# A layer norm, attention and mixture-of-experts layer: order of the first product's blocks, an early gather of half the next down weights, and the place of a permutation

**Profile.** The page is one execution under the profiler, slowest core; times in us unless marked ns, Lnnn a source line. Parts: engine busy times, 40 slices in busy tenths (PEclk is TensorE's granted clock), DMA queues, the critical chain, the costliest instruction groups (busy, mean ns, idle before and its releaser), DMA issues.

```text
span 2992.7 us, 32172 instructions; the slowest of 8 cores (2953.0 to 2992.7 us)
## 1 busy us (share of the span) xinstructions
PE 2596.6 (87%) x12219; PEld 1169.3 (39%) x12451; DVE 1177.0 (39%) x1209; ACT 250.8 (8%) x291; POOL 503.7 (17%) x380
## 2 busy tenths in 40 slices
PE   3799695998799999999788798867769895999999
PEld 1345242443344444444333333323324342444444
DVE  0354200112012113333555555645646572444555
ACT  0244300010000000000000000000000000000000
POOL 1000000002100000000234223423423450111110
PEclk7899897999899999999899778989889997999999
DMA  9975989963235437655999989798996647777776
GB/s 176 191 208 173 178 153 162 196 152 57 43 120 127 120 85 141 132 111 110 192 188 187 193 166 188 160 193 178 195 175 151 147 113 273 219 226 244 222 223 211
DMA packets 418327, 499.41 MB, mean 167 GB/s; under 512 B 319344, under 2 KB 360448, under 8 KB 397952
## 3 DMA queue, kind: packets, MB, share of 16 engines
q0 software_dynamic: 72272, 217.76, 38.3%
q1 hardware_dynamic: 292864, 141.16, 22.7%
q10 hardware_dynamic: 53040, 138.43, 14.1%
HBM read 1222.49 MB, written 141.60 MB: 456 GB/s over the span
## 4 chain that ended last, share of the span: by engine, by line
PE 66%; DMA 19%; SPq 4%; issue 3%; another core or an unknown queue 3%; DVE 3%; POOL 1%; DVEq 0%; POOLq 0%
PE psA L389 16%; PE psB L363 13%; PE psA L363 13%; DMA dn<-w_down,didx 9%; PE psB L411 8%; PE psA L435 7%; PE psB L449 7%; DMA gu<-w_up,gidx 4%; SPq L1090 4%; DMA hT<-hb 3%; DVE hb L701 2%; DMA rgb<-w_qkv 1%; DVE gu L728 1%; DMA dn<-w_down 1%
## 5 line engine op out<-in xcount | busy, mean ns | idle before, releaser
L389 PE MATMUL psA<-gu,tokT 128*128 128x512 bf16 x3447 | 781.7, 385 | 4.2
L411 PE MATMUL psB<-dn,hT 128*128 128x512 bf16 x1727 | 452.6, 424 | 215.8 <-DMA dn<-w_down,didx 160.2
L389 PEld LDWEIGHTS psA<-gu,tokT 128*128 128x128 bf16 x3520 | 348.5, 99 | 428.7 <-issue 57.7
L728 DVE COPY gu<-gu 128x8192 bf16 x152 | 355.3, 2341 | 262.0 <-PE psA L389 156.0
L411 PEld LDWEIGHTS psB<-dn,hT 128*128 128x128 bf16 x1760 | 185.8, 107 | 477.6 <-issue 326.3
L701 DVE TENSOR_TENSOR hb<-sil,psA 128x512 bf16<-128x512 bf16 x110 | 258.5, 2538 | 243.4 <-PE psA L389 243.4
L435 PE MATMUL psA<-xT,tokT 128*128 128x512 bf16 x1004 | 222.6, 379 | 1.1
L449 PE MATMUL psB<-vv,PT 128*128 128x512 bf16 x1003 | 222.2, 379 | 1.1
L710 DVE COPY yb<-psB 128x512 f32<-128x512 f32 x220 | 147.4, 691 | 191.1 <-PE psB L411 186.1
L1001 POOL DMA_INDIRECT gu<-w_gate,gidx x76 | 169.2, 2226 | 233.7 <-DVE gu L728 184.3
L363 PE MATMUL psA<-xT,lu 128*128 128x512 bf16 x502 | 117.5, 394 | 63.5 <-DVE ev L629 36.7
(11 more groups left out here) (157 smaller groups left out, 1462.2 us busy)
## 6 DMA issues: line engine op xcount, KB each, us to landing
y_d<-yb ACTq DMA_DIRECT2D x78, 512.0 KB
ysh_d<-yb ACTq DMA_DIRECT2D x32, 512.0 KB
pre<-x SPq DMA_DIRECT2D x16, 1024.0 KB, 5.4
ysh<-ysh_d SPq DMA_DIRECT2D x16, 1024.0 KB
out<-pre ACTq DMA_DIRECT2D x64, 256.0 KB, 10.1
lu<-w_qkv POOLq DMA_DIRECT2D x7, 2048.0 KB, 30.1
xch<-x ACTq DMA_DIRECT2D x13, 1024.0 KB, 9.4
A_d<-ev ACTq DMA_DIRECT2D x16, 512.0 KB, 7.9
```

What stands on the lines that cost most here:

```text
L389: last = te.matmul(bank(psA, 2 * part + n), tokT[i % 3][:, k * 128:(k + 1) * 128], gu[:, o:o + 512], start=(k == 0), stop=(k == 15))
L411: last = te.matmul(bank(psB, c), hT[i % 2][:, k * 128:(k + 1) * 128], dn[:, o:o + 512], start=(k == 0), stop=(k == 7))
L728: ve.tensor_copy(part_of(0, c), gu[:, bass.ds(at_slot + c * 8192, 8192)]).then_inc(s_cp, 1)
```

**Old kernel.**

| | before |
|---|---|
| median of 3 runs | 3206.26 us (3116.47 to 3416.66) |
| the profiled execution's own time | 2994.23 us |
| its span | 2992.7 us (cores 2953.0 to 2992.7) |
| granted TensorE clock, mean by core | 0.926 to 0.937 |
| PE busy | 2596.6 us, 87% |
| DVE busy | 1177.0 us, 39% |
| ACT busy | 250.8 us, 8% |
| POOL busy | 503.7 us, 17% |
| moved by DMA | 499.41 MB, mean 167 GB/s |

**Task.**

```python
xn = _layernorm(x)
# attention, one head of width 2048
q, k, v = split(xn @ w_qkv.T + b_qkv)
att = softmax(q @ k.T / sqrt(2048)) @ v @ w_out.T + b_out
# experts: 8, width 1024, two per token, and a shared one
h = rmsnorm(xn) * rms_weight
topv, topi = top_k(softmax(h @ router_w), 2)          # topv / sum(topv)
moe = sum over the two: topv * ((silu(h @ w_gate[e]) * (h @ w_up[e])) @ w_down[e])
sh = (silu(h @ sw_gate) * (h @ sw_up)) @ sw_down
out = x + att + moe + sh
```

**Modification.** The first product takes its blocks in pairs of left panels, in the order of `PAIRED`, and the loads, small products and transposes that hang on its order are moved with it. The tables and the program of the expert stage gather the first half of the next expert's down weights during the last tile of the expert before (where the next has more than one tile) into chunk 3 of the second slot, and VectorE copies it into `dn`; on every other tile that copy takes `dn` onto itself. The second gate chunk is gathered one tile later. `sil` is written permuted by ScalarE, and `hb` is written in order of addresses. `dn` lies behind `gu` as one tensor.

```diff
--- before.py
+++ after.py
@@ -37,8 +37,14 @@
     return 16 * (b // 3 + 1)
 
 
+PAIRED = ((0, 0), (0, 1), (1, 0), (1, 1), (0, 2), (1, 2), (0, 3), (1, 3),
+          (2, 0), (3, 0), (2, 1), (3, 1), (2, 2), (3, 2), (2, 3), (3, 3))
+
+
 def group(b):
 
+    if b < 16:
+        return PAIRED[b]
     return (b % 4, (b - 48) // 4) if b >= 48 else (b // 4 % 4, b % 4)
 
 
@@ -172,7 +180,8 @@
...
-        gu = at("gu", 0, [128, 2 * SLOT], BF16)
+        gu = at("gu", 0, [128, 2 * SLOT + 8 * D], BF16)
+        dn = gu[:, 2 * SLOT:2 * SLOT + 8 * D]
...
@@ -182,7 +191,6 @@
...
-        dn = at("dn", 128, [128, 8 * D], BF16)
...
@@ -302,13 +314,14 @@
...
-                q, (u, n) = b // 4, group(b)
+                u, n = group(b)
+                q = u if b < 16 else b // 4
...
-                if 0 < q < 12 and b % 4 == 0:
+                if b in (2, 8, 9) or 16 <= b < 48 and b % 4 == 0:
...
-                if b < 4:
+                if b in (1, 4, 6):
...
@@ -324,10 +337,11 @@
...
-                            last = te.matmul(tiny(m, m + 1), L[:, k * 512 + m * 128:k * 512 + (m + 1) * 128],
+                            last = te.matmul(tiny(m, m + 1), lu[b // 4 % 3][:, k * 512 + m * 128:k * 512 + (m + 1) * 128],
...
-                elif b == 12:
+                elif b == 8:
+                    te.wait_ge(s_cs2, 8 * 16)
...
@@ -400,6 +414,8 @@
...
+                        if TS < i < TL and h == 0:
+                            te.wait_ge(s_cd, i - TS)
...
@@ -598,24 +614,37 @@
...
-                    ve.tensor_scalar(fc[k][:, :], it[:, :], 2.0 + k, None, op0=ALU.is_lt)
-                    ve.tensor_scalar(fd[k][:, :], it[:, :], 2.0 + k, None, op0=ALU.is_equal)
...
+                ve.tensor_scalar(fd[0][:, :], it[:, :], 1.0, None, op0=ALU.is_equal)
...
+                    ve.tensor_scalar(fc[k][:, :], it[:, :], 1.0 + k, None, op0=ALU.is_lt)
+                    ve.tensor_scalar(fd[k][:, :], it[:, :], 1.0 + k, None, op0=ALU.is_equal)
+                ve.tensor_scalar(dv[:, :], lst[:, :], -1.0, 1.0, op0=ALU.mult, op1=ALU.add)
...
+                ve.tensor_mul(only[:, :], eq[:, :], lst[:, :])
+                ve.tensor_mul(more[:, :], eq[:, :], dv[:, :])
...
+                ve.tensor_add(fd[0][:, :], fd[0][:, :], only[:, :])
...
+                    ve.tensor_mul(fc[k][:, :], fc[k][:, :], lst[:, :])
+                ve.tensor_scalar(same[:, :], more[:, :], -1.0, 1.0, op0=ALU.mult, op1=ALU.add)
+                ve.tensor_mul(dv[:, 0:NS - 1], lst[:, 0:NS - 1], more[:, 1:NS])
+                ve.memset(dv[:, NS - 1:NS], 0.0)
...
+                ve.tensor_mul(pw[1][:, :], same[:, :], kfs[:, 296:335])
...
+                    ve.tensor_add(fd[k][:, :], fd[k][:, :], fc[k][:, :])
...
-                    ve.tensor_mul(fc[k][:, :], fc[k][:, :], lst[:, :])
...
-                    ve.tensor_add(fc[k][:, :], fc[k][:, :], fd[k][:, :])
...
-                    ve.scalar_tensor_tensor(gidx[:, c * NS:(c + 1) * NS], (eq, eq, fc[0], fc[1])[c][:, :], -OFF,
+                    ve.scalar_tensor_tensor(gidx[:, c * NS:(c + 1) * NS], (eq, fd[0], fd[1], fd[2])[c][:, :], -OFF,
...
-                    ve.scalar_tensor_tensor(didx[:, h * NS:(h + 1) * NS], eq[:, :], -OFF, rd[h][:, :],
+                for k, (valid, row) in enumerate(((only, rd[0]), (eq, rd[1]), (dv, rw[0]))):
+                    ve.scalar_tensor_tensor(didx[:, k * NS:(k + 1) * NS], valid[:, :], -OFF, row[:, :],
...
@@ -698,9 +727,17 @@
                         ve.wait_ge(s_st[1], st_need(61))
                     elif i >= 2:
                         ve.wait_ge(s_hT[i % 2], 16 * (i // 2))
-                ve.tensor_tensor(hb[i % 2][:, :].rearrange("t (j p) -> t p j", p=128)[:, 64 * n:64 * n + 64, :],
-                                 sil[:, n * 512:(n + 1) * 512].rearrange("t (p j) -> t p j", j=8),
-                                 bank(psA, 2 + n).rearrange("t (p j) -> t p j", j=8), op=ALU.mult).then_inc(s_h, 1)
+                ve.tensor_tensor(v3(hb[i % 2], 8)[:, :, 64 * n:64 * n + 64],
+                                 sil[:, n * 512:(n + 1) * 512].rearrange("t (j p) -> t j p", j=8),
+                                 bank(psA, 2 + n).rearrange("t (p j) -> t j p", j=8), op=ALU.mult).then_inc(s_h, 1)
+
+            def next_down(i, from_at):
+
+
+                ve.wait_ge(s_dh, i)
+                ve.wait_ge(s_ldn, 16 * (i - TS))
+                ve.wait_ge(s_ldd[0], 16 * (i - TS + 1))
+                ve.tensor_copy(dn[:, 0:8192], gu[:, bass.ds(from_at + (2 * SLOT - 8192), 8192)]).then_inc(s_cd, 1)
 
             def y_evac(i):
                 for c in range(4):
@@ -725,6 +762,8 @@
...
+                if c == 3 and i > TS + 1:
+                    ve.wait_ge(s_ldn, 16 * (i - 1 - TS))
...
@@ -746,6 +785,15 @@
...
+                    for reg in temporaries(first) + [reg]:
+                        ve.free_register(reg)
+                if TS < i < TL:
+                    t = i - TS
+                    first = nc.next_id()
+                    reg = ve.alloc_register(f"down_of_{i}")
+                    ve.reg_mov(reg, ((words[2 + t // 20] >> (t % 20)) & 1) * 8192)
+                    from_at = ve.snap(reg, donate=True, min_val=0, max_val=8192)
+                    next_down(i, from_at)
...
@@ -875,7 +923,8 @@
...
-                    sc.activation(sil[:, n * 512:(n + 1) * 512], bank(psA, n), AF.Silu).then_inc(s_sil, 1)
+                    sc.activation(sil[:, n * 512:(n + 1) * 512].rearrange("t (j p) -> t j p", j=8),
+                                  bank(psA, n).rearrange("t (p j) -> t j p", j=8), AF.Silu).then_inc(s_sil, 1)
...
@@ -921,9 +970,9 @@
...
-                for b in (u, u + 4, u + 8, u + 12):
+                for b in [b for b in range(16) if group(b)[1] == u]:
...
-                gp.wait_ge(s_mm, 16 * (q - 2))
+                gp.wait_ge(s_mm, {4: 32, 5: 60, 6: 64, 7: 80}[q])
...
@@ -944,20 +993,20 @@
...
                 load_r(0, 4 * k4, 4 * k4 + 4, s_p0[k4])
             load_r(1, 0, 16, s_R[1])
+            load_q(1, 1, 0, 16, s_L[1])
             load_r(2, 0, 16, s_R[2])
             load_r(3, 0, 16, s_R[3])
-            load_q(1, 1, 0, 16, s_L[1])
...
-            gp.wait_ge(s_mm, 16)
+            gp.wait_ge(s_mm, 4 * 7)
...
-            for b in range(13, NBK):
+            for b in range(11, NBK):
...
-                if b in (13, 18, 21, 24):
-                    u = {13: 0, 18: 1, 21: 2, 24: 3}[b]
+                if b in (11, 18, 21, 24):
+                    u = {11: 0, 18: 1, 21: 2, 24: 3}[b]
...
@@ -998,15 +1047,31 @@
...
+                    if c == 3 and t >= 2:
+                        gp.wait_ge(s_ldn, 16 * (t - 1))
+                        gp.wait_ge(s_cd, t - 1)
...
+            def dn_ahead(i):
+                t = i - TS
+                gp.wait_ge(s_ld[3], 16 * (t + 2))
+                if t > 0:
+                    gp.wait_ge(s_cd, t)
+                gp.wait_ge(s_cp, 4 * t + 4)
+                gp.indirect_dma_start(out=part_of(1, 3), out_offset=None, in_=wd_rows,
+                                      in_offset=bass.IndirectOffsetOnAxis(ap=didx[:, 2 * NS + t:2 * NS + t + 1],
+                                                                          axis=0),
+                                      bounds_check=top_w, oob_is_err=False).then_inc(s_ldn, 16)
+
...
-                if h == 0:
+                if h == 1:
+                    gp.wait_ge(s_dmm, 4 * i)
+                elif i in (TS, TL):
...
-                    gp.wait_ge(s_dmm, 4 * i)
+                    gp.wait_ge(s_cd, i - TS)
...
@@ -1036,17 +1101,24 @@
...
                         ahead(i + 1, c)
-                elif i == TL - 1:
+                if i == TS:
+                    dn_half(i, 0)
+                if i >= TS:
+                    dn_half(i, 1)
+                    if i < TL - 1:
+                        dn_ahead(i)
+                if i > TS:
+                    dn_half(i, 0)
+                if i == TL - 1:
...
+                    gp.wait_ge(s_ldn, 16 * (NS - 2))
+                    gp.wait_ge(s_cd, NS - 2)
...
-                if i >= TS:
-                    dn_half(i, 0)
-                    dn_half(i, 1)
...
@@ -1084,7 +1156,7 @@
...
-                sp.wait_ge(s_mm, 4 * (13 + n))
+                sp.wait_ge(s_mm, 4 * (10, 12, 14, 16)[n])
...
```

More of the change, by code:

```diff
@@ L157, in build_nc @@
         s_ldd = [S(f"dn_in{h}") for h in range(2)]
+        s_ldn = S("next_dn_in")
+        s_cd = S("dn_copied")
         s_smm = S("score_mm")
@@ L210, in build_nc @@
         gidx = small("p", "gidx", [128, 4 * NS], I32)
-        slw = small("p", "slw", [128, 2], I32)
-        didx = small("p", "didx", [128, 2 * NS], I32)
+        slw = small("p", "slw", [128, 4], I32)
+        didx = small("p", "didx", [128, 3 * NS], I32)
         sidx = small("p", "sidx", [128, NS], I32)
@@ L272, in build_nc @@
         lst = small("r", "lst", [128, NS], F32)
[L273 to L276, removed]
+        fc = [None] + [small("r", f"fc{i}", [128, NS], F32) for i in (1, 2)]
```

(56 more changed lines are left out.)

**Forecast.** It took TensorE's waits at the front and in the expert stage as the bound. Gains of 45 + 35 + 10 = 90 us of a 2993 us span, 3.0 percent, gave 3110 us from 3206; range 2960 to 3215 us.

**Effect.** Change in run time: +9.7%.

| | before | after |
|---|---|---|
| median of 10 runs each | 3177.82 us (3006.41 to 3416.66) | 3307.17 us (3241.04 to 3649.32) |
| ratio, 95% interval | 1 | 1.0966 (1.0881 to 1.1052) |
| the profiled execution's span | 2992.7 us | 3286.7 us (cores 3116.3 to 3286.7) |
| PE busy | 2596.6 us, 87% | 2590.1 us, 79% |
| DVE busy | 1177.0 us | 1076.0 us |

The kernel became 9.7 percent slower. The ratio leaves out executions in which one of the chip's two dies ran at a lower clock, while the medians of all runs, which differ by 4.1 percent, include them. TensorE does the same work and the DMAs move the same bytes in more time.

The account below looks back on a forecast made before the run.

Parts of the forecast that it names:

- I take 35 us of the 160.2: Expert stage: spreading the gathers at each change of expert cuts PE's 160.2 us wait for down weights by 35 us.
- The rival, 3280 us: Expert stage: VectorE, waiting for the extra gather, delays evacuation and chunk copies some 4 us in 38 tiles; slower, chance 0.09.
- costs nothing on the path: Expert stage: the added down-half copy, some 2.3 us a tile on VectorE, hides beside TensorE's more than 20 us.
- The permutation, 10 us: Expert stage: reading permuted brings the hb product from 2538 ns near 0.8 us, taking 10 of 43.7 us waiting.
- The front, 45 us: First two products: paired blocks cut panel waits about 16 us, token wait 25.9 us, traffic a few more; 45 us.
- the 16 us: First product: two blocks of work per arriving panel should remove about 16 us of the 25.6 us panel waits.

**Why the prediction was wrong.**

The forecast was 3110 us, 3 percent faster, from three gains: 45 us at the front, 35 us of the wait for down weights, 10 us from the permutation. The kernel took 3307 us and was 9.7 percent slower (ratio 1.0966). The main cause is in the experts' stage: TensorE's wait for down weights, which was to fall by 35 us, rose from 160.2 to 461.4 us on the slowest core. It has two parts, the early gather of half the down weights and the gate chunk gathered a tile later. Each was tried without the other on a kernel with the paired blocks and the permutation; that kernel, with neither part, is at 0.9894 (0.9816 to 0.9972) of the time before. Below, "rest" is a core's span from the first matmul of the shared expert to the end, median of the eight cores of a profiled execution: 1888 us before, 2132 after.

**The early gather and its waits.** The first down half is gathered ahead into a place that the last up chunk also uses. So GpSimd has to wait for that chunk to land, the next chunk has to wait for the copy out of it, and the tile's ordinary, mostly empty down gather stands behind both in the same program. GpSimd stood 449.8 us for that landing on the slowest core. VectorE in turn waits for the early gather before it copies the last chunk, 391 us in the median core. With the early gather whole, and the gate chunk in its old tile, the kernel took 1.0551 (1.0461 to 1.064) of the time before, 192 us more rest than the kernel with neither part. Waits alone cost some of that: with only the wait for the up chunk's landing added to the kernel before, it took 1.0204 (1.0108 to 1.03), 65 us more rest. How the remainder divides between the other waits, the copy and the bytes that are fetched early isn't shown. The bytes matter: the changed kernel with all its waits, and the gate chunk late, but no early bytes took 1.030 (1.0113 to 1.0486), and the bytes are worth the 163 us of rest from there to the change.

**The gate chunk gathered a tile later.** It brings most of the stretches in which transposing DMAs crawl. Added alone, it made packets of SyncE's queue, which holds the transposes, take 0.42 us in place of 0.023 in a window of 80 us, with 62 GB/s moved in place of 193; in such a stretch of the changed kernel a packet took 0.45 us at 58 GB/s. Alone the later chunk added 107 us to the rest (142 in the median over cores 0 to 3, 67 over cores 4 to 7), through waits for hT, the transposed activations that the down product takes, which rose from 49.9 to 252.3 us on one core. Put back in the changed kernel it took 96 us away and left 4 of 18 transposes that held the queue for over 40 us. There the price shows at another place: TensorE waited only 21 us for hT, and its wait for down weights fell from 447 to 355 us (medians). With the transposes of the experts' tiles replaced by plain copies and the gathers left as they were, the stretches were gone and the kernel ran at 0.9773 (0.9707 to 0.9839), but the copies also move in fewer and larger packets. What in the meeting of a transpose with this order of gathers makes the packets slow is open; the order, the part that the transposes or their small packets have in it, and the price are shown.

In the slow window with the later chunk alone the gathers' own queue lost as well, 3.69 MB in 80 us in place of 9.22, so the transposes don't only yield to it. The Trainium skill, DMA: Bandwidth & Descriptors, Rules for kernel authors, asks for transposes from different queues to be serialized and says that a transpose next to ordinary DMAs needs nothing. For the outputs no run here speaks against it; for the time these runs do, with 0.42 us for a packet that takes 0.023 otherwise.

Over the kernel with neither (rest 1844 us), the early gather with its waits adds 192 us (2037) and the chunk 107 (1951), 299 together, and the change has 288 (2132). That the two add up is partly chance, for their pieces don't: the late chunk with all the waits but no early bytes adds 125 us (1969), hardly more than the late chunk alone, and has 5 long transposes where the late chunk alone has 40. In the changed kernel 21 of 160 pieces of 40 us between 1500 and 2300 us are under 80 GB/s, 3 with the chunk put back, 6 with the late chunk alone, and none with the waits and the late chunk but no early bytes: the slowest stretches come mostly where the early bytes and the late chunk meet.

Step by step:

- *"I take 35 us of the 160.2"*, since the same bytes move and only 4 to 9 percent of the transfer engines' time is idle. This step failed: the wait rose by 301 us, to 461.4. The step counted bytes and free time and left out the order of waits. GpSimd's program was read for what it issues and not for what it now stands still for; a wait for a landing there is paid by every gather behind it. And the share of 0.91 and 0.96 was taken for a ceiling on what can be moved, while the kernel after had 0.98 at 131 GB/s.
- *The rival, 3280 us, with a chance of 0.09*: VectorE waits in order for the extra gather in a full queue, and that holds back the copies. Its first half came true and was undersized: VectorE waited 405.7 us for it on the slowest core, where the rival had some 4 us in each of 38 tiles, 152 us. What it left out is GpSimd, which stands still as well and holds back the gathers. That 3280 us lies near 3307 is luck: against its own base of 3206 us it is 2.3 percent slower, against 9.7 measured. How much of the loss comes through VectorE's wait alone was not tried. Its condition was visible in the diff (the copy of the last chunk waits for the early gather's landing), and it deserved far more than 0.09.
- *"costs nothing on the path"*, of the added copy of 2.3 us a tile. Not separated from its waits; the copy took 86.0 us in all, and no run had it alone.
- *The permutation, 10 us, VectorE's product near 0.8 us.* The mechanism was right: 2538 to 683 ns. The term was too small: alone it took 46 us off the rest (1888 to 1842). It didn't come through a shorter wait for hT, which went from 44 to 58 us in the median core; the wait for down weights went from 175 to 135. VectorE's last chunk copy comes behind the product, and a gather of GpSimd behind that copy, and its waits for VectorE fell from 436.9 to 346.4 us between 1440 and 2700 us (slowest core of each), which fits: the gathers would be issued earlier.
- *The front, 45 us.* This step failed too: none of it came. The median start of the shared expert moved from 1084 to 1091 us, and over the seven kernels with paired blocks, the changed one among them, it lies between 1075 and 1122, over the three without them between 1072 and 1093.

The front's timeline shows where it went. PE before, core 0: blocks 7 and 8 of the first product, its last, and the first two of the second (psA and psB out of xT):

```profile
182.89 13.98 PE L363 MATMUL psB<-rgb,lu 128*128 128x512 bf16 x63
196.70 13.98 PE L363 MATMUL psA<-rgb,lu 128*128 128x512 bf16 x63
...
305.77 13.98 PE L363 MATMUL psB<-rgb,lu 128*128 128x512 bf16 x63
342.61 16.33 PE L363 MATMUL psA<-xT,lu 128*128 128x512 bf16 x63 [22.85 <-DMA xT<-xn_d]
358.77 13.98 PE L363 MATMUL psB<-xT,lu 128*128 128x512 bf16 x62
```

The same core with paired blocks and no early gather: blocks 7, 8 and 9, the end of block 13, block 15, and the first two of the second product:

```profile
172.12 13.98 PE L371 MATMUL psB<-rgb,lu 128*128 128x512 bf16 x63
...
196.52 15.78 PE L371 MATMUL psA<-rgb,lu 128*128 128x512 bf16 x62 [0.24 <-issue]
215.64 13.97 PE L371 MATMUL psB<-rgb,lu 128*128 128x512 bf16 x63 [3.34 <-DMA lu<-w_qkv]
...
294.72 1.46 PE L371 MATMUL psB<-rgb,lu 128*128 128x512 bf16 x3 [10.20 <-issue]
...
320.68 13.98 PE L371 MATMUL psB<-rgb,lu 128*128 128x512 bf16 x63
334.49 13.98 PE L371 MATMUL psA<-xT,lu 128*128 128x512 bf16 x63
372.00 15.28 PE L371 MATMUL psB<-xT,lu 128*128 128x512 bf16 x62 [23.53 <-DMA xT<-xn_d]
```

Block 7 begins at 172.12 in place of 182.89 us: 11 of the 16 us were there. Between it and block 8 lies the bias product that the old order has before block 12. Then a wait of 3.34 us for the fourth left panel, a gap of 10.20 us within block 13 and smaller ones give the gain back, and block 15 begins at 320.68 in place of 305.77 us. The first transposed group is there in time; the second isn't, and the second product's second block starts at 372.00 in place of 358.77 us. The wait for the tokens moved by a block; what holds the transposes and block 13 was not tried. In the changed kernel a wait inside block 14 took more on some cores, 34.3 us on core 0 and 26.9 us on core 5: TensorE waited for VectorE to take away a small product's result. On core 5 VectorE had itself waited 29.03 us for a store of the blocks' results (`A_d`) shortly before.

**What to carry to other kernels.**

A transfer issued earlier is only early if nothing in its issuing engine's program has to stand still for it: list, for each engine, what stands in its program behind every new wait, empty gathers included. A prefetch into a place that another prefetch uses ties the two to each other's landing, on every iteration. And when gathers are moved near transposing DMAs, look at packet times and at long transposes in SyncE's queue before the busy share: here 0.98 busy was 131 GB/s.

**What the runs showed of the hardware that was not expected.**

- Transposing DMAs beside gathers fell, in some orders of issue, into stretches in which one of them held its queue for 40 to 100 us and a packet took 0.42 to 0.45 us in place of 0.023, on single cores and not on others at once: with the ordinary down halves issued ahead of the early one, two cores took about 1923 us from the shared expert to the end and the other six 2094 to 2252 us.
- An indirect gather with no index in bounds isn't free in the HBM count of the page of the profile. The 37 added gathers raised it from 1222.49 to 1377.68 MB, 155.2 MB or 37 x 4.19 MB, the size of 128 rows of 8192 fp32 each, in the kernel where none of their indices is ever in bounds as well, while the bytes of the queues stayed at 499.5 MB. Whether these reads happen or are only counted wasn't tried.
- A product of 128x512 with one operand in PSUM takes 2538 ns when it writes bf16 with a stride and 683 ns when it reads the PSUM operand with a stride and writes in order of addresses; ScalarE's part stayed at 594 ns with either order.
